# Experts: the first tile's pieces of V split ahead of its rows, the last tile's pieces of W_out ahead of the transposed intermediate rows

## The edit

Tile 0: ScalarE and VectorE split the four pieces of V first and the transposed rows (`x_high`, `x_low`) behind them; it was the other way round. Last tile: three of the four pieces of W_out are split ahead of `y_high` and `y_low`, the fourth behind them; all four stood behind. `copy_out(last - 1)`, which frees the bank for the last W_out, moves from ahead of the four splits to behind them. No work is added or left out.

```diff
--- before.py
+++ after.py
@@ -1643,6 +1643,8 @@
                         buf = (buffer_of(act, s), 0 if first else buffer_of(act, s - 1))
                         for k in range(PCS):
                             split(s, b, V_, k, buf)
+                        if first:
+                            x_high(0, 0)
                         if not first:
                             y_high(s - 1)
                             if not (isinstance(s, int) and s < 2):
@@ -1660,14 +1662,15 @@
                             x_high(s + 1, 1 - b)
                         if not first:
                             split(s, 1 - b, O_, PCS - 1, buf)
-                    x_high(0, 0)
                     for s in range(4):
                         step(s, s % 2, first=(s == 0))
                     tiles(act, 4, step)
+                    buf = (0, buffer_of(act, last))
+                    for k in range(PCS - 1):
+                        split(last + 1, last % 2, O_, k, buf)
                     y_high(last)
+                    split(last + 1, last % 2, O_, PCS - 1, buf)
                     copy_out(last - 1, (last - 1) % 2)
-                    for k in range(PCS):
-                        split(last + 1, last % 2, O_, k, (0, buffer_of(act, last)))
                     copy_out(last, last % 2)
 
                 @block.vector
@@ -1701,6 +1704,8 @@
                         buf = (buffer_of(dve, s), 0 if first else buffer_of(dve, s - 1))
                         for k in range(PCS):
                             rest(s, V_, k, buf)
+                        if first:
+                            x_low(0, 0)
                         if not first:
                             y_low(s - 1)
                         for k in range(PCS):
@@ -1730,13 +1735,14 @@
                         c.link(dve.tensor_tensor(slot_p[:, :], slot_p[:, :], p0, ALU.mult))
                         dve.tensor_tensor(slot_p[:, :], slot_p[:, :], p1, ALU.add).then_inc(row_ok, 1)
 
-                    x_low(0, 0)
                     step(0, 0, first=True)
                     row_tables()
                     tiles(dve, 1, step)
+                    buf = (0, buffer_of(dve, last))
+                    for k in range(PCS - 1):
+                        rest(last + 1, O_, k, buf)
                     y_low(last)
-                    for k in range(PCS):
-                        rest(last + 1, O_, k, (0, buffer_of(dve, last)))
+                    rest(last + 1, O_, PCS - 1, buf)
 
 
 # ---- launch: one core; inputs and outputs as the reference has them ----
```

## The computation

```python
router_logits = x_flat @ router_w.T + router_b          # 8 experts, top 2
...
for e in range(N_EXPERTS):
    tok, slot = jnp.nonzero(top_ids == e, size=CAPACITY, fill_value=(N, 0))
    w = probs_pad[tok, slot][:, None]
    xin = x_pad[tok]
    a = xin @ W[e]                                      # 512 -> 1024
    b = xin @ V[e]
    y = a * (b * jax.nn.sigmoid(b)) @ W_out[e]          # 1024 -> 512
    out = out.at[tok].add(y * w)
x = x + out
```

## Baseline

| | us |
|---|---|
| time, median of 3 runs | 1893.08 (1889.43 to 1894.84) |
| profiled execution, its own time | 1893.84 |
| its span in the trace | 1892.1 |

### Profiler output for the unedited kernel

How to read it: one execution, slowest core, us unless ns; L and a number is a source line. 1 busy time by engine, 2 the same in 40 slices (tenths; PEclk the granted TensorE clock), 3 DMA queues, 4 the chain that set the end, 5 groups by cost and what they waited for, 6 DMA issues and landing times. The chain is left out here.

```text
span 1892.1 us, 26892 instructions
## 1 busy us (share of the span) xinstructions
PE 1680.0 (89%) x7634; PEld 1271.1 (67%) x7634; DVE 1384.1 (73%) x2411; ACT 1081.0 (57%) x1945; POOL 543.9 (29%) x705
## 2 busy tenths in 40 slices
PE   6899999999999986688799899878873999999996
PEld 4488888888888874465366457434352788888884
DVE  4255556555565562399999999999953899999995
ACT  2644444444444433666666566555522788888884
POOL 0200000000000002278688678667723011111011
PEclk9899999999999997799789879879975999999998
DMA  5000001000012004411211201200056076445112
GB/s 206 28 28 29 29 28 56 28 28 28 28 41 76 1 1 105 157 46 45 90 34 56 90 23 45 90 0 1 1 196 223 18 243 217 161 161 166 27 29 61
DMA packets 87568, 138.01 MB, mean 73 GB/s; under 512 B 11040, under 2 KB 43952, under 8 KB 87456
## 3 DMA queue, kind: packets, MB, share of 16 engines
q1 hardware_dynamic: 81840, 123.73, 19.2%
q0 software_dynamic: 5648, 13.37, 3.4%
HBM read 225.22 MB, written 20.92 MB: 130 GB/s over the span
## 5 line engine op out<-in xcount | busy, mean ns | idle before, releaser
L1007 PE MATMUL bankY<-state_C,ident 128*128 128x256 f32 x1024 | 363.9, 456 | 85.4 <-POOL state_C L926 82.4
L926 POOL TENSOR_TENSOR state_C<-state,BC_rows 128x256 f32<-128x256 f32 x512 | 389.8, 761 | 168.6 <-DVE state L1208 158.8
L1208 DVE TENSOR_TENSOR_SCAN state<-dA,bank_dx 128x256 f32<-128x256 f32 x512 | 345.0, 674 | 13.2 <-DVE bank_dx L1166 8.2
L1007 PEld LDWEIGHTS bankY<-state_C,ident 128*128 128x128 f32 x1024 | 188.3, 211 | 240.7 <-POOL state_C L926 194.3
L1094 ACT ACTIVATE dA<-delta,channel_params 128x252 f32<-128x252 f32 x512 | 248.3, 502 | 131.3 <-DVE state L1208 129.2
L661 DVE TENSOR_REDUCE neg_max<-bankS 128x1 f32<-128x512 f32 x128 | 88.3, 690 | 213.6 <-PE bankS L526 208.2
L1166 DVE TENSOR_TENSOR bank_dx<-bank_dx,BC_rows 128x256 f32<-128x256 f32 x512 | 210.7, 412 | 1.1
L262 PE MATMUL bankJ<-Wv_HL,ctxT_HL 128*128 128x512 f32 x768 | 195.1, 404 | 1.5 <-DVE ctxT_HL L275 1.5
L262 PE MATMUL bankJ<-ctxT_HL,Wk_HL 128*128 128x512 f32 x768 | 192.2, 399 | 0.0
L855 POOL DMA_DIRECT2D channel_params<-in_L_attn_A_log x1 | 0.9, 913 | 628.7 <-POOLq L491 628.7
L262 PEld LDWEIGHTS bankJ<-Wv_HL,ctxT_HL 128*128 128x128 f32 x768 | 144.4, 193 | 32.4 <-issue 1.9
(11 more groups left out here) (223 smaller groups left out, 2724.2 us busy)
## 6 DMA issues: line engine op xcount, KB each, us to landing
Ve<-in_L_ffn_V SPq DMA_DIRECT2D x25, 2048.0 KB
We<-in_L_ffn_W SPq DMA_DIRECT2D x25, 2048.0 KB
Woe<-in_L_ffn_W_out SPq DMA_DIRECT2D x25, 2048.0 KB
ctx_rows<-in_ctx SPq DMA_DIRECT2D x16, 1024.0 KB, 5.5
Win<-in_L_attn_W_in SPq DMA_DIRECT2D x64, 256.0 KB, 2.9
BC_rows<-bc_scratch SPq DMA_DIRECT2D x16, 1024.0 KB, 10.6
slot_rows_scratch<-zeros SPq DMA_DIRECT2D x23, 258.0 KB, 6.5
slot_rows<-slot_rows_scratch SPq DMA_DIRECT2D x23, 256.0 KB, 2.7
```

The source lines that it names most:

```text
L926: pl.tensor_tensor(hc[:, n % 4, :], hs[:, n % 4, :], BC[:, q % 2, 1, n, :], ALU.mult).then_inc(hc_ok, 1)
L1007: pe.matmul(bankY[j % 2][:, 0:QT], ident[:, :], hc[:, n % 4, :], start=(n == 0), stop=(n == N - 1)).then_inc(y_mm, 1)
L1208: dve.tensor_tensor_scan(hs[:, n % 4, :], dA[:, i % NA, :], bx[i % NX], 0.0, ALU.mult, ALU.add).then_inc(sc, 1)
```

## Forecast, written ahead of the run

TensorE was taken to bound the experts' stage, with gains only in its waits ahead of the first and last groups: head -1.2, tail start -1.15, clock -0.8, about -3.1 us, giving 1890.0 us, range 1887.0 to 1893.2.

## On the chip

Change in run time: -0.16%.

| | before | after |
|---|---|---|
| time, median of 22 runs each | 1892.74 us | 1889.80 us |
| lowest to highest | 1889.43 to 1895.04 | 1886.12 to 1892.41 |
| profiled execution, its span | 1892.1 us | 1890.7 us |

The ratio of after to before is 0.9984, with a 95% interval of 0.9978 to 0.9991: 2.9 us less, inside the 0.3% that count as no change here.

A forecast was written before the change was run, and what follows sets the result against it.

The forecast's parts named there:

- Head, earlier pieces: Ahead of the first group: V's pieces ready during the scatters, first matmul hangs on the rows alone, 1.4 us sooner.
- Head, the price: First tile: four subtractions (4.6 us) beside GpSimd's scatters delay the rows, at most 0.8 us, likelier 0.2.
- The head's -1.2 us: Wait ahead of the first group: first matmul 1.4 us sooner, against scatters slowed by likelier 0.2 us.
- The forecast's rival: First tile: subtractions block scatters outright, rows up to 4.8 us later, head loses 3.4, time 1895.3; slower given 0.04.
- Head, the first group's time: First group after the head's wait: its 7.31 us stay, as its clock is low after a long idle either way.
- Tail, the start: Ahead of the last group: pieces 0 to 2 split earlier, matmul starts at about 1868.65, 1.15 us sooner.
- Tail, the clock: Last group: with 2.6 us of idle the clock may stay up, worth 1.65 us; given one half, -0.8.
- the 4.2 of the forecast: Whole kernel: the gain in us if the last group's whole clock gain came.

## Looking back

### Why the sum was right and two of its terms were not

The main cause of the measured gain, 1892.74 to 1889.80 us, is the last tile alone: with only that half of the change the kernel took 1889.18 us (0.9985 of before, 0.9976 to 0.9994), with only the first tile's half 1893.19 us (1.0005, 0.9995 to 1.0016); the runs of the kernel before that stand beside these two have a median of 1892.16 us. In the traces the last tile's half is an earlier start of the last group, 1.46 us, and a clock that stayed up, 1.55 us. The forecast of 1890.0 us hit, and in part by luck: a head that gave nothing was made up for by a tail that gave more.

- **Head, earlier pieces: right.** The forecast had the first matmul wait for the rows alone once V was split ahead. It does: it starts 1.41 us after the transposes in place of 3.05, which is worth 1.64 us where 1.4 was forecast.
- **Head, the price: mis-sized.** The forecast priced VectorE's subtractions of V's pieces, now beside GpSimd's scatters of the rows, at 0.2 us, at most 0.8, from one scatter that took 1.16 us beside small VectorE operations in place of 0.96. They cost 1.85 us: two scatters took 1.83 and 1.96 us beside the four 128x1024 subtractions. With the subtractions held back until the scatters were nearly through, and ScalarE's splits left where they were, the longest scatter took 1.16 us again. The head's -1.2 us came out as +0.2: from one of VectorE's last operations in the routing to the first matmul it was 25.93 to 26.18 us in three traces with V's pieces early and not held back, 25.72 to 25.78 in three with them late. The forecast's rival, a block by the subtractions for their whole 4.8 us, named the right pair of engines with too high a price.
- **Head, the first group's time: held in the change's trace, not in all.** The forecast kept the group's 7.31 us, since its clock is low either way. It took 7.24 us in the trace of the change. But in the four other traces with V's pieces early, behind the same 1.41 us of wait, it took 7.36, 7.81, 8.04 and 8.51 us, against 7.31, 7.36 and 7.40 in the three with them late: the clock stood at 0.50 for a longer or shorter part of it. That can eat up a head that starts sooner; how often it does was not measured.
- **Head, how VectorE and GpSimd get in each other's way.** The Trainium skill's page SBUF — State Buffer, section "Who interferes with whom", says that a VectorE instruction with two inputs in SBUF contends with a GpSimd instruction that reads SBUF. The Trainium skill's same page, section "SBUF: two separate sides", says that whichever of the two starts first holds the shared ports for its whole instruction. The traces agree that GpSimd's scatters suffer, and show how much: 0.86 and 0.99 us for two scatters, each less than the 1.22 us of one subtraction, and 1.85 of the 4.63 us of all four. Which resource is contended for no run here shows.
- **Tail, the start: right, a little short.** Three pieces of W_out are split while the group before runs, and slot_out, moved behind the fourth, ends the wait. It fell from 3.72 to 2.26 us, 1.46 in place of the 1.15 forecast: slot_out ended 2.60 us after the high parts of y began (1869.65 - 1867.05), 0.2 sooner than laid out, and the last group followed it in 0.06 us in place of 0.15.
- **Tail, the clock: right mechanism, sized at half.** The forecast gave one half to the chance that the clock stays up behind the shorter wait, 0.8 us. In the trace after the change the granted clock is 1.00 and the last group takes 5.74 us in place of 7.29, the full 1.55. That this is clock, not pieces that come one by one, was shown from both sides: with two spare copies ahead of slot_out the wait was 3.41 us, every piece was ready, and the group took 7.40 us, with the clock down to 0.50; with the kernel before and its wait filled with transposes the group took 5.72 us at 1.00, and the kernel 0.9988 of before (0.9979 to 0.9998).
- **The sum.** -1.2 - 1.15 - 0.8 = -3.1 was forecast; one trace of each kernel gives +0.2 - 1.46 - 1.55 = -2.8, and the medians -2.9. (With the head at 1.2 the whole clock gain makes 4.0 us; the 4.2 of the forecast leaves out the head's price of 0.2.)
- **What stays open.** The wait's length does not settle the clock alone. Behind 2.26 us of wait the last group took 5.74 us in three traces and 7.33 us in a fourth; behind 3.4 to 3.7 us it took 7.29 to 7.40 us in all three. The share of executions that keep the clock up was not measured. The Trainium skill's page TensorE: Matmul & The Clock Gate, section "What's actually happening", says that the clock follows how busy TensorE has been of late; the wait filled with transposes agrees, 5.72 us in place of 7.29.

### What to carry to other kernels

Work moved into an engine's idle time is free only if no neighbour on the critical path pays for it: ahead of moving VectorE's two-input subtractions beside GpSimd's scatters, price them against the scatters, and place them behind those where they still end in time. When TensorE waits a few us ahead of its last work, count the slow clock behind the wait too: here, in the one trace of the change, it was worth as much (1.55 us) as the wait that was saved (1.46 us). And look at each half of a change by itself, since a right total can hide a half that does nothing.

### What the runs showed that was not expected

- Two scatters of GpSimd took 1.83 and 1.96 us in place of 0.97 beside VectorE's 4.63 us of subtractions, and none did beside ScalarE's 3.90 us of copies of the same pieces: the scatter at 1431.39, alone with them, took 0.97. With the subtractions begun in the middle of another scatter the loss was 1.19 us in place of 1.85, so where they begin counts too.
- A semaphore that GpSimd's program counts up behind its sixteen scatters fired during the sixth, so it says nothing of how far the scatters are; one that the fifteenth scatter counts up on landing does (VectorE's rests then began 1.5 us after the sixteenth's start).
- The first group took 7.24 to 8.51 us in five traces in which it started 1.41 us after the transposes, with the clock at 0.50 until it rose, so 1.3 us hang on when it rises. Where it started 1.42 us sooner, counted from the routing's end, than with the change, it took 0.80 us more.
